# A Mamba scan on four engines: one spread product instead of two, the D term at the end of a unit, and two products later

## The chip, the cores and the metric

The kernel runs on one core of one Trainium2 chip. The metric is the device time of one execution in microseconds (us); the median of three runs of the kernel before is 1322.75 us (1321.11 to 1323.17).

The engines of the core have a queue each and run side by side: TensorE (PE in the rows; PEld is its weight load), VectorE (DVE), ScalarE (ACT), GpSimd (POOL), and SyncE (SP), which issues transfers. They meet only at semaphores. An engine works its queue in order, so an instruction that waits holds up all behind it.

## The reference

The program is one layer: a bidirectional Mamba block, a mixture of eight experts, an RWKV-like block, and the experts again. The change lies in the Mamba block alone. Cut to that:

```python
def _mamba(x, in_proj_w, conv_w, conv_b, x_proj_w, dt_proj_w, dt_proj_b, A_log, D, out_proj_w):
    xi, z = jnp.split(x @ in_proj_w.T, 2, axis=-1)
    xp = jnp.pad(xi, ((0, 0), (D_CONV - 1, 0), (0, 0)))
    xc = _silu(conv_b + sum(xp[:, k:k + l, :] * conv_w[:, k] for k in range(D_CONV)))
    dbl = xc @ x_proj_w.T                        # 8 columns for dt, 16 of B, 16 of C
    dt = softplus(dbl[..., :DT_RANK] @ dt_proj_w.T + dt_proj_b)
    dA = exp(dt[..., None] * -exp(A_log))        # 256 channels x 16 states
    dBu = (dt * xc)[..., None] * Bm[:, :, None, :]
    def step(h, inp):                            # over time
        dA_t, dBu_t, C_t = inp
        h = dA_t * h + dBu_t
        return h, einsum('bdn,bn->bd', h, C_t)
    y = ys.transpose(1, 0, 2) + xc * D
    return (y * _silu(z)) @ out_proj_w.T
```

It runs once over the sequences and once over their mirror, with weights of its own each time. As the kernel is called, there are 16 sequences of 256 tokens with 128 features.

## The kernel before, in words

The Mamba block is a pipeline over 16 units. A unit is two sequences (512 tokens) in one direction, with its 256 inner channels as two halves of 128 partitions. Each unit goes through 16 steps, one for each state n; s is the number of the step over all units (256 of them), and k (or n) its number in the unit. A step is this chain:

- ScalarE computes dA for the two halves (line 799, `act_decay`), three steps ahead, into a ring of four.
- TensorE fills X[s % 2], two banks of PSUM, one for each half of the channels (`pe_input`, one step ahead of the scan). There are two kinds of states. In the "turned" states ScalarE has already scaled a transposed dt·xc by B (line 815), and TensorE turns it back with eight transposes (line 614). In the eight "spread" states (0, 2, 4, 7, 8, 9, 13, 15, and the first steps) TensorE spreads row n of B over all partitions by a bf16 product with a selecting matrix (line 620): the same product twice, once into each bank, since B does not depend on the channel. VectorE then multiplies X by du = dt·xc in place (line 1298).
- VectorE scans (line 1303): h = dA·h + X, along 1024 elements.
- GpSimd multiplies h by C, which a transfer has spread over the partitions (line 970).
- TensorE adds the 16 states in Y, two banks, by eight transposes each (line 637, `pe_sum`), three steps behind the scan (LAG). Ahead of state 0 it waits until ScalarE has taken Y of the unit before away (line 647, `m_yout`), and then starts Y with xc·D: eight products with a diagonal matrix (line 632).

Beside this, the inputs of the next two units and the outputs of the last are worked off by tasks through the two remaining banks, in the order that the table PLAN writes out: a task, the unit it belongs to relative to the current one, and for each of its products the step in which TensorE issues it. `conv` is the four taps of the convolution (line 673), `z` the other half of the input product (668), `xp` B, C and the dt columns (683), `dt` (687), `bT` and `duT` transposes (691, 698), `back` the turned Y (703), `out` the output product (712), `t0` transposes (678). ScalarE or VectorE empties the bank in the step of the task's last product, behind its own work of that step. A task's first product waits until the bank has been emptied of the task two before it. GpSimd has more in steps 2 to 7: it splits B and C into bf16 parts (856 to 865) and computes dt and du (844, 848).

TensorE's queue in step s is: the input of s + 1, the products that PLAN gives this step, the sum of s - 3. The input of s + 1 waits for scan s - 1, because it writes the bank that this scan read. The scan of s waits for its X, its dA, and for the GpSimd product of s - 4 (a ring of four). ScalarE's dA of s + 3 waits for scan s - 1.

## Time and profile before

| | us |
|---|---|
| median of the runs | 1322.75 |
| the profiled execution | 1322.54 |
| its span, first to last instruction | 1320.7 |
| VectorE busy | 1058.5 (80%) |
| TensorE busy | 996.8 (75%) |
| GpSimd busy | 944.3 (71%) |
| ScalarE busy | 865.6 (66%) |

The busy shares are means over stages. The Mamba units run from about 100 to 850 us; the experts and the other block follow, on other instructions. Busy times are sums of rows, which can overlap a little at their ends, and a row's duration is somewhat longer than the distance from its start to the next one's start on a busy engine.

### The profile page before, as it was taken

How to read it: one execution, taken by the hardware profiler on the slowest of the kernel's cores; microseconds unless marked ns; L12 is line 12 of the kernel's file. 1: busy time of each engine (PE TensorE's matmuls, PEld its weight loads, DVE VectorE, ACT ScalarE, POOL GpSimd, SP SyncE). 2: the span in 40 equal slices, each digit the busy share in tenths (PEclk: the TensorE clock that was granted, in tenths of full speed). 3: DMA queues.
4: the chain of work that ended last, by engine and by line, in shares of the span. 5: the costliest groups of instructions: out<-in, count | busy, mean ns of one | idle time of the engine just before them, and what ended most of it. 6: DMA issues, size and time to landing. Idle time of an engine off the chain costs nothing.

```text
span 1320.7 us, 17176 instructions
## 1 busy us (share of the span) xinstructions
PE 996.8 (75%) x6058; PEld 754.4 (57%) x6058; DVE 1058.5 (80%) x1420; ACT 865.6 (66%) x1504; POOL 944.3 (71%) x509
## 2 busy tenths in 40 slices
PE   5789889899899899898898887635364454987472
PEld 2466666666766766776676665634352233666362
DVE  6599999998999999999998999988028998565611
ACT  3799998998998998998998987241223233332130
POOL 3399899898998998998898997957443232334633
PEclk9899999999999999999999988755586866987576
DMA  5224433323422322322322224131121000000115
GB/s 150 73 89 115 127 91 103 129 82 111 122 88 78 93 87 78 94 85 79 95 82 82 88 86 133 39 128 37 61 82 41 0 0 0 1 1 17 41 57 143
DMA packets 76566, 101.92 MB, mean 77 GB/s; under 512 B 7256, under 2 KB 40920, under 8 KB 76096
## 3 DMA queue, kind: packets, MB, share of 16 engines
q1 hardware_dynamic: 73408, 94.46, 23.6%
q0 software_dynamic: 3072, 6.36, 1.4%
q8 instruction: 49, 0.80, 0.2%
q14 instruction: 37, 0.30, 0.1%
HBM read 85.49 MB, written 15.30 MB: 76 GB/s over the span
## 4 chain that ended last, share of the span: by engine, by line
DVE 35%; PE 30%; issue 16%; POOL 9%; ACT 8%; DMA 2%; POOLq 0%; SPq 0%; DVEq 0%; ACTq 0%
DVE r L1303 12%; DVE PS L1298 7%; PE PS L673 4%; PE PS L637 4%; PE PS L614 4%; POOL dispatched L403 3%; DVE rows_out L552 3%; PE PS L683 2%; DVE stats L535 2%; PE PS L393 2%; ACT wo L799 2%; POOL wi L970 2%; PE PS L687 2%; DVE work L1384 2%; PE PS L382 2%
## 5 line engine op out<-in xcount | busy, mean ns | idle before, releaser
L970 POOL TENSOR_TENSOR wi<-r,work 128x1024 f32<-128x1024 f32 x256 | 602.5, 2368 | 85.5 <-DVE r L1303 80.5
L1303 DVE TENSOR_TENSOR_SCAN r<-wo,PS 128x1024 f32<-128x1024 f32 x256 | 576.4, 2279 | 24.9 <-PE PS L614 20.4
L637 PEld LDWEIGHTS PS<-ident,wi 128*128 128x128 f32 x2048 | 238.8, 143 | 81.6 <-issue 68.9
L637 PE MATMUL PS<-ident,wi 128*128 128x128 f32 x2048 | 272.2, 277 | 3.8 <-POOL wi L970 3.8
L815 ACT ACTIVATE work<-work,bT 128x256 f32<-128x256 f32 x508 | 215.3, 496 | 0.2
L799 ACT ACTIVATE wo<-work,acols 128x510 f32<-128x510 f32 x256 | 168.3, 710 | 9.3 <-DVE r L1303 6.9
L614 PE MATMUL PS<-ident,work 128*128 128x128 f32 x1016 | 139.9, 283 | 38.3 <-DVE r L1303 38.3
L799 ACT ACTIVATE wo<-x,acols 128x510 f32<-128x510 f32 x256 | 167.4, 710 | 1.9 <-DVE x L1285 1.3
L614 PEld LDWEIGHTS PS<-ident,work 128*128 128x128 f32 x1016 | 117.8, 145 | 48.0 <-DVE r L1303 47.4
L673 PE MATMUL PS<-xT,w_misc 128*128 128x512 f32 x256 | 121.7, 601 | 1.7 <-ACT xT L572 1.7
L546 POOL TENSOR_TENSOR rstd<-var,minus_half 128x8 f32<-128x8 f32 (+1 forms) x24 | 54.7, 2281 | 95.2 <-DVE var L541 95.2
L620 PE MATMUL PS<-parts,sel 96*128 96x512 bf16 x258 | 79.0, 388 | 30.4 <-DVE r L1303 29.9
L1298 DVE TENSOR_TENSOR PS<-x,PS 128x1024 f32<-128x1024 f32 x65 | 79.0, 1215 | 13.7 <-PE PS L620 12.9
L1298 DVE TENSOR_TENSOR PS<-work,PS 128x1024 f32<-128x1024 f32 x64 | 77.8, 1215 | 5.0 <-PE PS L620 4.4
L403 POOL DMA_INDIRECT dispatched<-rows_out,put_at x64 | 62.2, 972 | 21.4 <-issue 18.5
L673 PEld LDWEIGHTS PS<-xT,w_misc 128*128 128x128 f32 x256 | 48.2, 193 | 43.5 <-issue 34.8
L425 POOL DMA_INDIRECT combined<-work,back_at x32 | 30.7, 961 | 52.1 <-DVE work L519 46.6
L519 DVE TENSOR_SCALAR work<-PS,work 128x128 f32<-128x128 f32 x32 | 9.8, 346 | 51.8 <-PE PS L382 51.8
L371 PE MATMUL PS<-ident,work 128*128 128x128 f32 x32 | 7.8, 426 | 52.4 <-DMA work<-dispatched 52.3
L552 DVE TENSOR_SCALAR rows_out<-x,mv,rstd 128x128 f32<-128x128 f32 x120 | 40.3, 410 | 8.1 <-POOL rstd L546 8.1
L620 PEld LDWEIGHTS PS<-parts,sel 96*128 96x128 bf16 x258 | 21.2, 99 | 44.5 <-DVE r L1303 42.2
L303 ACT ACTIVATE work<-PS,cols 128x512 f32<-128x512 f32 x8 | 6.2, 777 | 60.2 <-PE PS L371 59.9
(191 smaller groups left out, 1716.2 us busy)
## 6 DMA issues: line engine op xcount, KB each, us to landing
work<-c_rows SPq DMA_DIRECT2D x256, 256.0 KB, 3.2
x<-x_in SPq DMA_DIRECT2D x8, 512.0 KB, 5.8
combined<-slots SPq DMA_DIRECT2D x4, 1024.0 KB, 6.0
r<-combined SPq DMA_DIRECT2D x8, 512.0 KB, 6.1
dispatched<-slots SPq DMA_DIRECT2D x2, 1040.0 KB, 7.2
work<-dispatched SPq DMA_DIRECT2D x8, 260.0 KB, 3.5
wi<-wi_in SPq DMA_DIRECT2D x1, 2048.0 KB, 8.6
wo<-wo_in SPq DMA_DIRECT2D x1, 2048.0 KB, 13.1
```

Source lines behind the costliest of these rows:

```text
L403: nc.gpsimd.indirect_dma_start(out=dispatched[f], out_offset=bass.IndirectOffsetOnAxis(ap=put_at[:, j:j + 1], axis=0), in_=rows_out[:, j, ...
L546: nc.gpsimd.tensor_tensor(rstd[:, which, tiles_of(q)], var[:, which, tiles_of(q)], minus_half[:, which], ALU.pow).then_inc(sem(f"{name}_rs ...
L552: last = nc.vector.tensor_scalar(dst[:, j, :], src[:, j, :], mv[:, j, 0:1], rstd[:, which, j:j + 1], ALU.subtract, ALU.mult)
L614: last = nc.tensor.transpose(X[s % 2][:, h, P * i:P * i + P], uT[:, j % U_RING, i, P * h:P * h + P], ident[:])
L620: last = nc.tensor.matmul(X[s % 2][:, h, :], sel[:, n, :], parts[:, u % 2, :], start=True, stop=True)
L637: last = nc.tensor.matmul(y4[:, i, h, :], hC[:, s % RING, UT * h + P * i:UT * h + P * i + P], ident[:], start=False, stop=(n == STATE - 1 ...
L673: last = mm(g2, convw[:, rev, part, P * h:P * h + P], xT[:, seqs, off:off + T], start=(part == 0), stop=(part == TAPS - 1))
L799: last = nc.scalar.activation(seqs_of(dA[:, s % RING, UT * h:UT * h + UT])[:, :, on], seqs_of(dt[u % 2][:, h, :])[:, :, on], ACT.Exp, scal ...
L815: last = nc.scalar.activation(uT[:, j % U_RING, i, :], duT[:, u % 2, i, :], ACT.Copy, scale=bT[:, u % 2, i, n:n + 1])
L970: nc.gpsimd.tensor_tensor(halves_of(hC[:, s % RING]), halves_of(hs[:, s % RING]), Cs[:, s % C_RING, :].rearrange("p (h t) -> p h t", h=1). ...
L1298: nc.vector.tensor_tensor(X[s % 2], du[u % 2], X[s % 2], ALU.mult).then_inc(sem("m_dbu"), 1)
L1303: nc.vector.tensor_tensor_scan(hs[:, s % RING, way], dA[:, s % RING, way], flat(X[s % 2])[:, way], 0.0, ALU.mult, ALU.add).then_inc(sem("m ...
```

## The change

There are four edits.

1. In a spread state TensorE issues the selecting product once, into the first bank of X. VectorE's multiplication reads that bank twice (a broadcast over the halves) and writes both banks. It goes over the halves in falling order, so that the first bank is overwritten last.
2. The eight D products are no longer ahead of state 0. They stand ahead of the sums of states 10 (two), 11 (two) and 12 (four), which TensorE issues in steps 13, 14 and 15. The first transposes of state 0 start the banks. ScalarE's overwriting of xc now waits for the sum of state 12 of that unit instead of state 0.
3. The taps of the convolution of half 0 go to steps 1, 2, 2, 3 instead of 1, 1, 2, 2. ScalarE empties this bank in step 3.
4. The second `z` product goes to step 13 instead of 12.

```diff
-PLAN = [("xp", 1, 0, [0, 0]), ("conv", 2, 0, [1, 1, 2, 2]), ("dt", 1, 0, [4]), ("dt", 1, 1, [5]),
+PLAN = [("xp", 1, 0, [0, 0]), ("conv", 2, 0, [1, 2, 2, 3]), ("dt", 1, 0, [4]), ("dt", 1, 1, [5]),
...
-        ("bT", 1, 0, [10]), ("duT", 1, 0, [10]), ("duT", 1, 1, [11]), ("z", 2, 0, [12]), ("z", 2, 1, [12])]
+        ("bT", 1, 0, [10]), ("duT", 1, 0, [10]), ("duT", 1, 1, [11]), ("z", 2, 0, [12]), ("z", 2, 1, [13])]
...
+D_STATES = {10: (0,), 11: (1,), 12: (2, 3)}
...
-                for h in range(HALVES):
-                    last = nc.tensor.matmul(X[s % 2][:, h, :], sel[:, n, :], parts[:, u % 2, :], start=True, stop=True)
+                last = nc.tensor.matmul(X[s % 2][:, 0, :], sel[:, n, :], parts[:, u % 2, :], start=True, stop=True)
...
-            if n == 0:
-                if u > 0:
-                    pe.wait_ge(sem("m_yout"), u)
-                for i in range(UTILES):
-                    for h in range(HALVES):
-                        nc.tensor.matmul(y4[:, i, h, :], xc[u % 3][:, h, P * i:P * i + P], diagD[:, reverse(u), h, :],
-                                         start=(i % 2 == 0 and h == 0), stop=False)
+            if n == 0 and u > 0:
+                pe.wait_ge(sem("m_yout"), u)
+            for i in D_STATES.get(n, ()):
+                for h in range(HALVES):
+                    nc.tensor.matmul(y4[:, i, h, :], xc[u % 3][:, h, P * i:P * i + P], diagD[:, reverse(u), h, :],
+                                     start=False, stop=False)
...
-                                            ident[:], start=False, stop=(n == STATE - 1 and i % 2 == 1 and h == 1),
-                                            is_transpose=True)
+                                            ident[:], start=(n == 0 and i % 2 == 0 and h == 0),
+                                            stop=(n == STATE - 1 and i % 2 == 1 and h == 1), is_transpose=True)
...
-                    act.wait_ge(sem("m_ysum"), STATE * (v - 3) + 1)
+                    act.wait_ge(sem("m_ysum"), STATE * (v - 3) + max(D_STATES) + 1)
...
-                        nc.vector.tensor_tensor(X[s % 2], du[u % 2], X[s % 2], ALU.mult).then_inc(sem("m_dbu"), 1)
+                        spread = X[s % 2][:, 0:1, :].broadcast_to([P, HALVES, UT])
+                        nc.vector.tensor_tensor(X[s % 2][:, ::-1, :], du[u % 2][:, ::-1, :], spread,
+                                                ALU.mult).then_inc(sem("m_dbu"), 1)
```

TensorE's queue at the beginning of a unit, steps 1 to 4, before. The names are output<-weights,data of the program; 620 and 614 are inputs of a scan, 673 taps, 632 the D products, 637 sums, 687 is dt:

```order
L620 MATMUL PS<-parts,sel 128x512 x2
L673 MATMUL PS<-xT,w_misc 128x512 x2
L637 MATMUL PS<-ident,wi 128x128 x8
L614 MATMUL PS<-ident,work 128x128 x8
L673 MATMUL PS<-xT,w_misc 128x512 x2
L637 MATMUL PS<-ident,wi 128x128 x8
L620 MATMUL PS<-parts,sel 128x512 x2
L632 MATMUL PS<-diagD,x 128x128 x8
L637 MATMUL PS<-ident,wi 128x128 x8
L614 MATMUL PS<-ident,work 128x128 x8
L687 MATMUL PS<-raw,w_misc 128x512
L637 MATMUL PS<-ident,wi 128x128 x8
```

The same stretch of TensorE's queue in the changed kernel, where lines 614 and 620 have become 616 and 621:

```order
L621 MATMUL PS<-parts,sel 128x512
L673 MATMUL PS<-xT,w_misc 128x512
L637 MATMUL PS<-ident,wi 128x128 x8
L616 MATMUL PS<-ident,work 128x128 x8
L673 MATMUL PS<-xT,w_misc 128x512 x2
L637 MATMUL PS<-ident,wi 128x128 x8
L621 MATMUL PS<-parts,sel 128x512
L673 MATMUL PS<-xT,w_misc 128x512
L637 MATMUL PS<-ident,wi 128x128 x8
L616 MATMUL PS<-ident,work 128x128 x8
L687 MATMUL PS<-raw,w_misc 128x512
L637 MATMUL PS<-ident,wi 128x128 x8
```

One tap has left the first of these steps and stands in the third of them, where the eight D products stood; each spread product is there once.

TensorE's queue at the end of a unit, from the input issued in step 12 to the sum of step 15, before (668 is `z`, 678 `t0`, which only some units have):

```order
L620 MATMUL PS<-parts,sel 128x512 x2
L668 MATMUL PS<-xT,w_misc 128x512 x2
L637 MATMUL PS<-ident,wi 128x128 x8
L614 MATMUL PS<-ident,work 128x128 x8
L637 MATMUL PS<-ident,wi 128x128 x8
L620 MATMUL PS<-parts,sel 128x512 x2
L678 MATMUL PS<-ident,rows_out 128x128 x4
L637 MATMUL PS<-ident,wi 128x128 x8
L620 MATMUL PS<-parts,sel 128x512 x2
L637 MATMUL PS<-ident,wi 128x128 x8
```

The same stretch in the changed kernel:

```order
L621 MATMUL PS<-parts,sel 128x512
L668 MATMUL PS<-xT,w_misc 128x512
L637 MATMUL PS<-ident,wi 128x128 x8
L616 MATMUL PS<-ident,work 128x128 x8
L668 MATMUL PS<-xT,w_misc 128x512
L632 MATMUL PS<-diagD,work 128x128 x2
L637 MATMUL PS<-ident,wi 128x128 x8
L621 MATMUL PS<-parts,sel 128x512
L678 MATMUL PS<-ident,rows_out 128x128 x4
L632 MATMUL PS<-diagD,work 128x128 x2
L637 MATMUL PS<-ident,wi 128x128 x8
```

The second `z` has gone behind the next input, and the D products stand in front of sums.

## Rows read from the trace of the kernel before

**Rows 1.** The page: its span, and the busy time, share and instructions of each engine.

```profile
span 1320.7 us, 17176 instructions
PE 996.8 (75%) x6058; PEld 754.4 (57%) x6058; DVE 1058.5 (80%) x1420; ACT 865.6 (66%) x1504; POOL 944.3 (71%) x509
```

**Rows 2.** Waits of VectorE, 100 to 860 us: total, times, longest.

```profile
DVE r L1303 <- PE PS L614: 19.6, 27, 0.9
DVE work L835 <- PE PS L703: 9.2, 14, 0.7
DVE PS L1298 <- PE PS L620: 7.2, 11, 0.7
DVE rows_out L839 <- PE PS L712: 1.9, 1, 1.9
```

**Rows 3.** Busy time of each engine in one pair of units (PE PEld DVE ACT POOL), clock.

```profile
409.70:509.16 99.46, 90.77 (x580) 67.57 (x580) 93.80 (x58) 92.47 (x167) 90.96 (x45) 0.98 0.28 86
```

**Rows 4.** VectorE in order of time: start, duration, line, idle before it and its releaser.

```profile
409.70 1.23 DVE L1298 TENSOR_TENSOR PS<-work,PS 128x1024 f32<-128x1024 f32 x1 [0.74 <-PE PS L620]
...
414.18 2.29 DVE L1303 TENSOR_TENSOR_SCAN r<-wo,PS 128x1024 f32<-128x1024 f32 x1 [0.93 <-PE PS L614]
417.13 2.29 DVE L1303 TENSOR_TENSOR_SCAN r<-wo,PS 128x1024 f32<-128x1024 f32 x1 [0.66 <-PE PS L614]
420.08 1.29 DVE L835 TENSOR_TENSOR work<-PS,work 128x512 f32<-128x512 f32 x2 [0.66 <-PE PS L703]
...
425.98 2.29 DVE L1303 TENSOR_TENSOR_SCAN r<-wo,PS 128x1024 f32<-128x1024 f32 x1
428.18 1.21 DVE L1298 TENSOR_TENSOR PS<-work,PS 128x1024 f32<-128x1024 f32 x1
429.42 8.82 DVE L1303 TENSOR_TENSOR_SCAN r<-wo,PS 128x1024 f32<-128x1024 f32 x4
```

**Rows 5.** TensorE in order of time at the beginning of that unit.

```profile
405.60 1.04 PE L614 MATMUL PS<-ident,work 128*128 128x128 f32 x8
406.48 1.89 PE L673 MATMUL PS<-xT,w_misc 128*128 128x512 f32 x4
408.20 1.03 PE L637 MATMUL PS<-ident,wi 128*128 128x128 f32 x8
409.07 0.60 PE L620 MATMUL PS<-parts,sel 96*128 96x512 bf16 x2
410.35 2.05 PE L632 MATMUL PS<-diagD,x 128*128 128x128 f32 x16 [0.68 <-ACT work L647]
412.24 1.04 PE L637 MATMUL PS<-ident,wi 128*128 128x128 f32 x8
413.11 1.04 PE L614 MATMUL PS<-ident,work 128*128 128x128 f32 x8
414.07 1.12 PE L687 MATMUL PS<-raw,w_misc 8*128 8x512 f32 x2
415.13 1.09 PE L637 MATMUL PS<-ident,wi 128*128 128x128 f32 x8
416.06 1.04 PE L614 MATMUL PS<-ident,work 128*128 128x128 f32 x8
```

**Rows 6.** Groups of lines over the whole trace: busy, mean ns, idle before.

```profile
L1298 DVE TENSOR_TENSOR PS<-x,PS 128x1024 f32<-128x1024 f32 x65 | 79.0, 1215 | 13.7 <-PE PS L620 12.9
L1303 DVE TENSOR_TENSOR_SCAN r<-wo,PS 128x1024 f32<-128x1024 f32 x256 | 576.4, 2279 | 24.9 <-PE PS L614 20.4
L1269 DVE TENSOR_TENSOR w_misc<-w_misc 128x1024 f32<-128x1024 f32 x2 | 2.4, 1216 | 0.0
```

**Rows 7.** Busy time in stretches of 5 us, as rows 3; the clock is third from the end.

```profile
445.00:450.00 5.00, 3.04 (x16) 1.75 (x15) 4.94 (x3) 5.00 (x11) 3.83 (x2) 1.00 0.36 105
495.00:500.00 5.00, 3.18 (x10) 2.17 (x11) 4.89 (x4) 5.00 (x11) 2.99 (x2) 0.71 0.21 78
835.00:840.00 5.00, 2.89 (x23) 2.29 (x22) 4.96 (x4) 0.40 (x1) 5.00 (x3) 1.00 0.00 0
```

**Rows 8.** TensorE around the low clock: one xp task, and transposes at either clock.

```profile
498.40 2.92 PE L683 MATMUL PS<-x,w_misc 128*104 128x512 f32 x4
...
832.83 1.04 PE L637 MATMUL PS<-ident,wi 128*128 128x128 f32 x8
833.70 0.60 PE L620 MATMUL PS<-parts,sel 96*128 96x512 bf16 x2
...
848.51 1.97 PE L637 MATMUL PS<-ident,wi 128*128 128x128 f32 x8 [0.34 <-POOL wi L970]
```

## The prediction

> **What bounds the kernel now.** I read the page's busy shares first, then VectorE's waits in the stage that the change touches, then one pair of units in order of time, on VectorE and beside it on TensorE. The shares [rows 1] say only that no engine is full over the whole span, since three stages are averaged. The stage of the units is another matter. In a pair of units of 99.46 us VectorE is busy for 93.80, ScalarE for 92.47, GpSimd for 90.96 and TensorE for 90.77 [rows 3]. Four engines stand within 3 us of each other, so what counts is who waits for whom. VectorE's waits from 100 to 860 us are short and all for TensorE [rows 2]: 19.6 us ahead of scans for the transposes of line 614, 9.2 ahead of the back products for line 703, 7.2 ahead of the multiplications for line 620, and one of 1.9 for an output product. The first three make 36.0 us over 16 units, some 2.3 in each.
>
> The order of time shows that they are one event per unit. The multiplication of state 4 waits 0.74, scan 5 waits 0.93, scan 6 0.66 and the back product 0.66 [rows 4], in sum 2.99. After that VectorE runs without a gap. Beside it TensorE has nothing but work [rows 5]. I take its prices there from start to start. Eight transposes 0.88 (405.60 to 406.48). Two taps 1.72 (406.48 to 408.20), so one tap 0.86. A sum 0.87 (408.20 to 409.07). The wait for line 647 is 0.68 and ends at 410.35. D products 1.89 (410.35 to 412.24). A dt product 1.06 (414.07 to 415.13). TensorE comes late out of the steps with taps and D, and VectorE meets this lateness as the four waits. So the bound in the stage is VectorE, with a hole of 2 to 3 us a unit that TensorE makes.
>
> **The change, part by part.** VectorE's own pace is read from the same rows: a scan 2.19 (8.82 us for four, less the overhang; 425.98 to 428.18 gives 2.20), a multiplication 1.24 (428.18 to 429.42) [rows 4]. So a turned step is 2.20 and a spread step 3.44.
>
> Halved spread product. Two bf16 products last 0.60 us [rows 5], 0.43 to 0.44 from start to start, as 833.70 follows on 832.83 and the next sum at 0.44. One saves 0.22. It stands in steps 1, 3, 6, 7, 8, 12, 14 and 15 of TensorE's queue. By itself it shortens the stretch before the hole by 0.44 of the 2.99.
>
> VectorE's multiplication keeps 1024 elements, one input in PSUM and one in SBUF. What is new is that the input steps back to the same 512 elements, that it reads one bank and writes another in its first half, and that the halves run downwards. None of this stands in the trace of an instruction with these operands. The nearest rows: line 1269 reads a broadcast input from SBUF and takes 1216 ns against 1215 for line 1298, and scans of the mirrored units run backwards at the mean of 2279 [rows 6]. Its bound on the good side is zero: the SBUF row of equal size is no faster. On the bad side I take the scan's 2279, which is 1.06 more. I take 1215, the nearest row, so zero.
>
> D products moved. Steps 1 to 3 lose 1.89. Steps 13 and 14 gain 0.47 each, and step 15 0.94 (1.89 / 8 = 0.236 each). All of it stands in front of a sum that is not wanted at once.
>
> Taps. Step 1 loses one tap (0.86), and step 3 gains it. In step 3 it stands where TensorE waited for line 647, so it fills that wait: 0.22 + 0.86 = 1.08 against 1.28 between the spread product and 410.35.
>
> Now the ledger of a unit's first steps: TensorE's work against the time from one scan's end to the next.
> Step 0: transposes 0.88, xp 1.72, sum 0.87 = 3.47, against 3.44.
> Step 1: 0.22 + 0.86 + 0.87 = 1.95 (was 3.03), against 2.20.
> Step 2: 3.47 against 3.44.
> Step 3: 0.22 + 0.86 + 0.2 of wait + 0.87 = 2.15 (was 0.44 + 0.84 + 1.89 + 0.87 = 4.04), against 2.20.
> Step 4: 0.96 + 1.06 + 0.93 = 2.95, against 3.44.
> Step 5: 2.95 against 2.20.
> To the end of step 5 this is 16.9 us against 16.9, where it was 3.47 + 3.03 + 3.47 + 4.04 + 2.95 + 2.95 = 19.9. The difference of 3.0 is the hole that the rows show. TensorE also has leeway: an input is issued when scan s - 1 ends, and is wanted only when scan s has ended, 2.2 us later, while it takes 1.04. So the lateness of 0.7 that step 5 leaves is invisible. I expect all four waits gone.
>
> The end of a unit. Step 12 is 0.22 + 0.86 + 0.87 = 1.95 of 2.20; 13 is 0.88 + 0.86 + 0.47 + 0.87 = 3.08 of 3.44; 14 is 0.22 + 0.47 + 0.87 = 1.56 of 2.20, and 2.0 with the transposes of t0; 15 is 0.22 + 0.94 + 0.87 = 2.03 of 3.44. The D products are hidden in TensorE's idle time there, and cost nothing. The later z is wanted by ScalarE only behind a table load and a Silu, so nothing waits.
>
> The added wait. The overwriting of xc now waits for the sum of state 12, issued in step 15, and it comes in step 3 of the next unit. It is met long before. What is new on ScalarE is that the convolution's bank is emptied behind dA and the scaling of step 3. Behind it in ScalarE's queue stand dA of step 7 and dt, and dt of half 1 on TensorE waits for this bank. By the prices above TensorE comes to that product in step 5, about 3 us after ScalarE has emptied the bank.
>
> What is late next. With the waits out, the pair of [rows 3] is 99.46 less VectorE's waits of 5.5 in it (2.99 in the one unit, the rest in the other) = 94.0. ScalarE has 92.5 of work in it and GpSimd 91.0. Both still fit, ScalarE with 1.5 us to spare over two units. They run three and four steps ahead or behind, so I expect few stalls, but not none: I put back 2 us over the stage.
>
> The clock. TensorE's granted clock is 1.00 at 445 us and 0.71 at 495 to 500 [rows 7], so part of that stretch ran at the lower level of 1.2 GHz instead of 2.4. There an xp task took 2.92 instead of 1.89 (the same four records as the 1.89 of the taps, [rows 5, 8]). Before the fall TensorE had stood idle for most of steps 13 to 15. The D products and z now fill that place, so the fall may go away, and with it the 0.74 in one unit of each pair; that is inside the 36.0 already.
>
> The Trainium skill, "TensorE: Matmul & The Clock Gate", section "Part 4: PE-mode transpose", says that transpose-mode work doesn't count as busy for the clock, which would speak against a change that takes true products out of steps 1 to 8. This trace does not agree: at 835 to 840 us TensorE has almost only transposes and stays at 1.00 [rows 7]. By that rule the low clock would be met more often than I take it, and the result would go towards the second rival below.
>
> The sum. The span of 1320.7 [rows 1] has 1.8 us around it in the profiled execution of 1322.54, and the median of the runs, 1322.75, lies 0.2 from it. Of the 36.0 us I leave out 0.5 that falls in the last unit, where GpSimd and not VectorE ends last. So 1322.5 - 35.5 + 2 = 1289.0 us. The likeliest case's own range is 1284 (all 38 us of waits and a calmer clock) to 1295.
>
> **The rivals.**
>
> First, half a gain. ScalarE or GpSimd becomes late in the same steps, since all four engines stand within 3 us in a pair [rows 3]. For it: ScalarE is busy without a gap from step 6 to step 2 of the next unit. Against it: there is still slack, and the rings are three and four deep. Half of 35.5 is lost: 1322.5 - 18 = 1305.
>
> Second, slower, by the clock. With 129 spread products gone (28 us) and the rest spread thin, TensorE falls to the low level in steps 3 to 6 of every unit. At that level a sum takes 1.97 instead of 1.04 [rows 8]. Steps 4 to 6 hold 2.95 + 2.95 + 1.96 = 7.9 us, so 5 us of them at half speed cost 5 more, less some 1.5 of leeway: 3.5 in each of 15 units = 52, and 1289 + 52 = 1341. It makes the kernel slower from 2.4 us a unit on (35.5 / 15). Against it: TensorE's longest idle times were at the end of the units and are being filled, and at 445 to 450 us it was busy for 3.04 of 5 and kept the clock [rows 7].
>
> Third, slower, by the multiplication. If rereading one bank of PSUM makes an element cost as in the scan, 129 × 1.06 = 137 us are added on the engine that bounds: 1426. From 35.5 / 129 = 0.27 us each on, the gain is gone. For it there is only that no row has this pattern; against it, line 1269.
>
> Fourth, nothing happens: the hole is not TensorE's queue but something that the rows name wrongly, and it stays: 1322.
>
> **How the numbers follow.** My forecast has 0.73, half a gain 0.13, the clock 0.06, the multiplication 0.05, nothing 0.03. All within 0.2% (2.6 us, about what a measurement of this kernel can tell from no change) is the last one. Faster by more is the first two and a milder form of the third and fourth: 0.88. Slower is 0.09. The range goes from 1283 to 1302: the forecast's own range, and most of the way to the half gain.
>
> **What would show it.** In VectorE's waits for lines 616, 621 and 703, 36 us should become under 4. The distance of two units should be about 94 instead of 99.5 us. The multiplication should stay at 1215 ns. The D products should stand in gaps, with no wait for line 647 in front of them, and the clock at the end of the units should stay at 1.00. I am wrong if VectorE now waits for dA (line 799) or GpSimd's product, if the multiplication has grown, or if the granted clock in steps 3 to 8 is under 0.9.

## The result and the profile after

The changed kernel is faster: 1281.68 us median (1280.73 to 1282.65, four runs) against 1321.93 (1318.47 to 1323.17, four runs) of the kernel before, ratio 0.9696 (95% interval 0.9681 to 0.9711). The forecast was 1289.0 with a range from 1283 to 1302. The direction and the mechanism held, but the gain was 40 us and not 34, and the time lies 1.3 us under the range.

The page of the changed kernel, as [rows 1]:

```profile
span 1280.8 us, 16933 instructions
PE 960.0 (75%) x5929; PEld 733.7 (57%) x5929; DVE 1052.4 (82%) x1420; ACT 859.5 (67%) x1504; POOL 941.5 (74%) x509
```

VectorE's largest waits in the changed kernel from 90 to 860 us (waiting line, releaser, total, times, longest), which answer to [rows 2]; lines 614 and 620 are now 616 and 621, and the scan and the multiplication are 1306 and 1300:

```profile
DVE rows_out L839 <- PE PS L712: 6.0, 2, 3.9
DVE shift L1324 <- POOL rstd L548: 1.7, 1, 1.7
DVE PS L1300 <- PE PS L621: 1.2, 2, 1.0
DVE work L835 <- PE PS L703: 0.9, 2, 0.4
DVE r L1306 <- PE PS L616: 0.6, 1, 0.6
```

The 36.0 us in 52 waits for lines 614, 620 and 703 have become 2.7 us in five. They stand in the second unit and in the last one. From the third unit to the fourteenth VectorE has no wait. (The 6.0 holds 3.9 us that belong to the chain behind the last unit, which the kernel before has too; its window in [rows 2] ends ahead of it.)

VectorE in order of time in the changed kernel, at the places of [rows 4] (start, duration, line, and the idle time before it, if any):

```profile
445.39 1.26 DVE L835 TENSOR_TENSOR work<-PS,x 128x512 f32<-128x512 f32 x2
446.57 1.22 DVE L1300 TENSOR_TENSOR PS<-x,PS 128x1024 f32<-128x1024 f32 x1
...
492.93 1.26 DVE L835 TENSOR_TENSOR work<-PS,work 128x512 f32<-128x512 f32 x2
...
719.96 6.64 DVE L1306 TENSOR_TENSOR_SCAN r<-wo,PS 128x1024 f32<-128x1024 f32 x3
726.52 1.26 DVE L835 TENSOR_TENSOR work<-PS,x 128x512 f32<-128x512 f32 x2
```

Three scans and the back products behind them stand without a gap, where two of the scans and the back products had waited. From one back product to that of the next unit it is now 47.53 us for a unit in which VectorE also adds an output (line 839) and makes four short resets (the MEMSETs of line 1309, now 1312), and 46.18 for one without. For the kernel before the same distances were 51.14 and 48.32 in the middle of the stage, and 50.0 for some of the second kind.

The groups of the multiplication (busy, mean ns, idle before), as [rows 6]:

```profile
L1300 DVE TENSOR_TENSOR PS<-x,PS 128x1024 f32<-128x1024 f32 x65 | 78.8, 1213 | 10.5 <-PE PS L621 9.8
L1300 DVE TENSOR_TENSOR PS<-work,PS 128x1024 f32<-128x1024 f32 x64 | 77.6, 1212 | 1.5 <-PE PS L621 1.2 <-issue 0.3
```

Reading one bank twice, across banks and downwards, costs what the plain form did.

TensorE at the beginning of a unit, which answers to [rows 5], and then at its end. Each fp32 product that is not a transpose counts as two records here, so the x8 of line 632 are four D products:

```profile
386.86 1.89 PE L673 MATMUL PS<-xT,w_misc 128*128 128x512 f32 x4
388.58 1.03 PE L637 MATMUL PS<-ident,wi 128*128 128x128 f32 x8
389.45 0.38 PE L621 MATMUL PS<-parts,sel 96*128 96x512 bf16 x1
389.67 1.02 PE L673 MATMUL PS<-xT,w_misc 128*128 128x512 f32 x2
390.73 1.09 PE L637 MATMUL PS<-ident,wi 128*128 128x128 f32 x8
...
395.00 1.09 PE L616 MATMUL PS<-ident,work 128*128 128x128 f32 x8 [0.23 <-DVE r L1306]
...
423.04 0.39 PE L621 MATMUL PS<-parts,sel 96*128 96x512 bf16 x1 [0.43 <-DVE r L1306]
423.26 1.06 PE L632 MATMUL PS<-diagD,x 128*128 128x128 f32 x8
424.16 1.04 PE L637 MATMUL PS<-ident,wi 128*128 128x128 f32 x8
```

Step 3 runs from 389.45 to 391.66, 2.21 us where the ledger had 2.15. TensorE now waits for VectorE in step 5, where it had come late, and also in step 15. The last three rows are step 15 with its four D products, which stands behind the stretch that the second queue at a unit's end shows above.

Where the 40 us went: the statistics behind the last scan begin at 844.73 us before and at 804.42 after, 40.3 earlier, and the first multiplication begins at 42.15 in both. So all of it is in the units, the first of which begins there and not at 100 us. What comes behind is no shorter (476.0 and 476.4 us of span).

```profile
844.73 1.62 DVE L535 BATCH_NORM_STATS2 stats<-rows_out 128x6 f32<-128x128 f32 x8
```

```profile
804.42 1.62 DVE L537 BATCH_NORM_STATS2 stats<-rows_out 128x6 f32<-128x128 f32 x8
```

I call this start of the statistics the end of the stage. It is the sharper measure for the experiments: what lies behind it took from 470.6 to 476.8 us over the fourteen profiled kernels, though all but one are the same there, so a span can be off by 6 us for reasons that no edit in the units has.

The end of the stage is not exact either. The multiplication behind VectorE's last long wait in the first unit begins at 56.11 us before, at 56.38 in the changed kernel, and between 55.36 and 59.38 over the fourteen; kernels with the same first unit differ by up to 3.2. Part of that is made up later. By the first back products they lie between 116.9 and 120.9 us (118.74 before, 117.51 changed). So a difference of 1 to 2 us between two stage ends says little by itself. The lengths of units are the sharpest measure: from the third unit on, most units of one kind agree within 0.02 us in a kernel whose clock stays up.

### The profile page after: what moved, and what is told of

It reads as the page before. It is cut to its first block, busy times and chain, and to the rows that moved or that the text cites. A ratio compares the mean times of both kernels' runs of the same rounds, so it can differ in the third digit from the quotient of the medians.

```text
span 1280.8 us, 16933 instructions
## 1 busy us (share of the span) xinstructions
PE 960.0 (75%) x5929; PEld 733.7 (57%) x5929; DVE 1052.4 (82%) x1420; ACT 859.5 (67%) x1504; POOL 941.5 (74%) x509
## 4 chain that ended last, share of the span: by engine, by line
DVE 39%; PE 22%; issue 19%; ACT 10%; POOL 8%; DMA 2%; POOLq 0%; DVEq 0%; SPq 0%; ACTq 0%
DVE r L1306 15%; DVE PS L1300 6%; ACT wo L799 4%; PE PS L673 3%; POOL dispatched L405 3%; ACT work L815 3%; PE PS L637 3%; DVE rows_out L554 3%; PE PS L616 2%; DVE stats L537 2%; PE PS L395 2%; DVE work L1387 2%; PE PS L384 2%; PE PS L1221 2%; POOL rstd L548 2%
## 5 line engine op out<-in xcount | busy, mean ns | idle before, releaser
L637 PEld LDWEIGHTS PS<-ident,wi 128*128 128x128 f32 x2048 | 234.3, 141 | 84.2 <-issue 66.3
L616 PEld LDWEIGHTS PS<-ident,work 128*128 128x128 f32 x1016 | 112.6, 142 | 56.2 <-DVE r L1306 54.8
L673 PE MATMUL PS<-xT,w_misc 128*128 128x512 f32 x256 | 124.9, 605 | 1.9 <-ACT xT L574 1.7
L1300 DVE TENSOR_TENSOR PS<-x,PS 128x1024 f32<-128x1024 f32 x65 | 78.8, 1213 | 10.5 <-PE PS L621 9.8
L1300 DVE TENSOR_TENSOR PS<-work,PS 128x1024 f32<-128x1024 f32 x64 | 77.6, 1212 | 1.5 <-PE PS L621 1.2
L621 PE MATMUL PS<-parts,sel 96*128 96x512 bf16 x129 | 50.4, 392 | 30.5 <-DVE r L1306 30.4
L554 DVE TENSOR_SCALAR rows_out<-x,mv,rstd 128x128 f32<-128x128 f32 x120 | 40.3, 413 | 8.1 <-POOL rstd L548 8.1
L328 PE MATMUL PS<-ident,rows_out 128*128 128x128 f32 x64 | 14.5, 390 | 40.1 <-DVE rows_out L554 28.4
```

What stands on the lines that cost most here:

```text
L554: last = nc.vector.tensor_scalar(dst[:, j, :], src[:, j, :], mv[:, j, 0:1], rstd[:, which, j:j + 1], ALU.subtract, ALU.mult)
L616: last = nc.tensor.transpose(X[s % 2][:, h, P * i:P * i + P], uT[:, j % U_RING, i, P * h:P * h + P], ident[:])
L621: last = nc.tensor.matmul(X[s % 2][:, 0, :], sel[:, n, :], parts[:, u % 2, :], start=True, stop=True)
L637: last = nc.tensor.matmul(y4[:, i, h, :], hC[:, s % RING, UT * h + P * i:UT * h + P * i + P], ident[:], start=(n == 0 and i % 2 == 0 and h ...
L673: last = mm(g2, convw[:, rev, part, P * h:P * h + P], xT[:, seqs, off:off + T], start=(part == 0), stop=(part == TAPS - 1))
L1300: nc.vector.tensor_tensor(X[s % 2][:, ::-1, :], du[u % 2][:, ::-1, :], spread, ALU.mult).then_inc(sem("m_dbu"), 1)
```

## The experiments

Two questions were open. Which of the four edits carries the gain, and by which way? And where do the 5 to 6 us come from that the waits didn't account for?

The theory: TensorE's lateness in steps 0 to 5 makes the hole in VectorE's queue, so an edit is worth the time it takes out of these steps. The rivals: one of the edits acts everywhere (the halved product in all eight spread steps), or work that is only moved changes nothing. Later a second part was added, the clock at the end of a unit.

The results in one table. The stage's end and the length of a unit (with output and resets / without) are from the profiled executions, and the clock is the mean granted clock from 120 to 710 us. A length stands for the middle of the stage; where the clock falls in some units and not in others, single units differ from it by up to 1.7 us.

| kernel | ratio (95% interval) | stage ends | units | clock |
|---|---|---|---|---|
| before | 1 | 844.7 | 51.14 / 48.32 or 50.0 | 0.97 |
| changed | 0.9696 (0.9681 to 0.9711) | 804.4 | 47.53 / 46.18 | 1.00 |
| edit 1 alone | 0.9962 (0.9946 to 0.9978) | 839.3 | 50.7 / 47.9 | 0.97 |
| edit 2 alone | 0.9703 (0.9684 to 0.9722) | 808.1 | 47.77 / 46.49 | 1.00 |
| edit 3 alone | 0.9910 (0.9890 to 0.9929) | 836.5 | 50.3 / 48.9 | 0.97 |
| edit 4 alone | 0.9989 (0.9971 to 1.0007) | 846.1 | 51.15 / 48.32 | 0.97 |
| changed, no edit 1 | 0.9683 (0.9665 to 0.9701) | 804.2 | 47.53 / 46.17 | 1.00 |
| changed, no edit 2 | 0.9864 (0.9849 to 0.9880) | 830.7 | 49.85 / 48.6 | 0.97 |
| changed, no edit 3 | 0.9679 (0.9661 to 0.9698) | 806.3 | 47.53 / 46.17 | 1.00 |
| before, fill at the end | 0.9889 (0.9858 to 0.9920) | 833.3 | 49.61 / 48.32 | 1.00 |
| before, no D term | 0.9732 (0.9701 to 0.9763) | 816.3 | 47.78 / 47.8 | 0.98 |
| changed, dose in step 3 | 0.9730 (0.9699 to 0.9761) | 813.5 | 48.23 / 46.88 | 1.00 |
| changed, last units filled | 0.9652 (0.9639 to 0.9666) | 802.2 | 47.53 / 46.17 | 1.00 |
| changed, units and tail filled | 0.9653 (0.9628 to 0.9679) | 803.2 | 47.53 / 46.18 | 1.00 |

### Each edit alone

Edit 1 alone, edit 2 alone, edit 3 alone and edit 4 alone are the parts of the diff shown above, each put into the kernel before.

> The kernel before with edit 1 alone: one spread product, read twice by VectorE. Theory of the lateness (TensorE comes late out of steps 0 to 5 and VectorE's four waits are that lateness, so an edit is worth what it takes out of these steps ahead of the wait for line 647, in 15 units): 0.22 us in step 1, and what is saved in step 3 turns into a longer wait for line 647; 3 to 7 us faster, and the multiplication stays at 1.21 us. Rival, that the halved product is the main part because it acts in all eight spread steps: 129 x 0.22 = 28 us faster. Rival, that the new operands cost VectorE: slower.

Measured: 0.9962, 5 us, within the expected 3 to 7. The halved product is not what carries the gain.

> The kernel before with edit 2 alone: the D products ahead of the sums of states 10 to 12. Theory of the lateness: 1.89 us leave step 3, of a hole of 2 to 3 us a unit, so 24 to 32 us faster, and one or two short waits a unit stay behind. A second claim goes with it: each wait of VectorE costs its idle time in the rows and 0.1 us more, because two scans without a wait between them overlap by 0.1 us in the rows (2.29 long, 2.19 apart); so the time should fall by the idle time that goes plus 0.1 for each wait that goes. Rival, that the products only change places and cost the same in steps 13 to 15: within 3 us of before.

Measured: 0.9703, 39 us, far more than the expected 24 to 32. The interval overlaps that of the whole change, and the stage ends 36.6 us earlier of the 40.3. VectorE's waits from 95 to 860 us in this kernel:

```profile
DVE rows_out L839 <- PE PS L712: 4.8, 2, 3.9
DVE r L1303 <- PE PS L615: 1.5, 1, 1.5
DVE work L835 <- PE PS L703: 1.2, 6, 0.2
```

Those are its waits for TensorE. All that is left of the hole is 0.2 us ahead of the back products, in every second unit. The D products took 1.89 us a unit, and the hole in the unit of [rows 4] was 2.99. So something else went with them, or had been in the 2.99. Both experiments on the clock below are about this.

The second claim, that each wait costs 0.1 us more than its idle time, came out. From the multiplication behind the long wait of the first unit (56.11 us before, 59.30 here) to the end of the stage it was 788.6 us and is 748.8, so 39.8 less. Over the same stretch VectorE's listed idle time fell by 35.5 us in 47 waits. The other 4.3 are 0.09 a wait.

> The kernel before with edit 3 alone: taps in steps 1, 2, 2, 3. Theory of the lateness: one tap of 0.86 us leaves step 1, and in step 3 it fills the wait for line 647, so 0.86 in 14 units where TensorE is late there: 8 to 14 us faster. Rival, that a product moved from one late step to another late step is worth nothing: within 3 us of before.

Measured: 0.991, 12 us, within the expected 8 to 14; by the stage's end 8.2.

> The kernel before with edit 4 alone: the second z in step 13. Theory of the lateness: it takes nothing out of steps 0 to 5, so within 2 us of before, unless it keeps TensorE busy enough at a unit's end that the granted clock no longer falls there in every second unit; then the 0.74 wait ahead of the multiplication of state 4 and 0.4 of scan 5's wait go in 7 units, up to 8 us faster. Rival, that z matters by itself: over 5 us with the fall of the clock still there.

Measured: 0.9989, no difference that can be told. The clock still falls at the ends of units (0.83 at 495 to 500 us, where it was 0.71 in [rows 7]), and the units are as long as before. The stage ends 1.3 us later because the second unit's back product came 1.45 later (120.19 against 118.74).

Alone, the four make 5.4 + 36.6 + 8.2 - 1.3 = 48.9 us by the stage's end, and together 40.3. They draw on the same hole.

### The changed kernel with one edit taken back

> The changed kernel without edit 1: two spread products again. Theory of the lateness: step 5 leaves 0.7 us of lateness where 1.1 are free, and 0.22 in step 1 and in step 3 come on top; 0 to 4 us slower than the changed kernel, so 1281 to 1286. Rival, that the halving carries the gain: 1300 or more.

Measured: 0.9683 against 0.9696 for the changed kernel, and the stage ends at 804.2 against 804.4. With the other edits in, halving the product is worth nothing.

> The changed kernel without edit 2: the D products ahead of state 0 again. Theory of the lateness: 1.89 us more in step 3 and the wait for line 647 in front of it, less some 0.4 free, in 15 units, and 0.1 for each of some 3 waits a unit: 20 to 28 us slower than the changed kernel, 1301 to 1310. Rival, that the other edits have made room for it: under 1290.

Measured: 1304.85 us, as expected (1301 to 1310). Waits are back in each unit, here in two of them. So is the low clock at the units' ends (0.70 at 390 to 395 us, 0.68 at 440 to 445), so this run takes back both of what edit 2 does:

```profile
406.68 2.29 DVE L1307 TENSOR_TENSOR_SCAN r<-wo,PS 128x1024 f32<-128x1024 f32 x1 [0.89 <-PE PS L616]
409.62 2.29 DVE L1307 TENSOR_TENSOR_SCAN r<-wo,PS 128x1024 f32<-128x1024 f32 x1 [0.66 <-PE PS L616]
412.36 1.29 DVE L836 TENSOR_TENSOR work<-PS,work 128x512 f32<-128x512 f32 x2 [0.45 <-PE PS L704]
455.38 2.29 DVE L1307 TENSOR_TENSOR_SCAN r<-wo,PS 128x1024 f32<-128x1024 f32 x1 [0.94 <-PE PS L616]
```

> The changed kernel without edit 3: taps in steps 1, 1, 2, 2 again. Theory of the lateness: step 1 has 0.86 more and the wait for line 647 is empty again, so step 3 ends as late as with the tap in it plus up to 0.8: 0 to 8 us slower than the changed kernel, 1281 to 1290. Rival, that it is needed for nothing once the D products are gone: within 1 us.

Measured: 0.9679, no difference that can be told in the time; the stage ends 1.9 us later, by one unit near its end (48.55 us long, where it had 46.18). So edit 2 is needed, and edits 1 and 3, each by itself, are spare room. Without 1, 3 and 4 at once (edit 2 alone) a unit is 0.3 us longer and the stage 3.7. Taking back edit 4 by itself was not tried.

### The clock at the end of a unit

The kernel before with TensorE kept at work in steps 14 and 15, its first steps untouched:

```diff
-                for h in range(HALVES):
-                    last = nc.tensor.matmul(X[s % 2][:, h, :], sel[:, n, :], parts[:, u % 2, :], start=True, stop=True)
+                for _ in range({15: 2, 0: 4}.get(n, 1) if s >= AHEAD else 1):
+                    for h in range(HALVES):
+                        last = nc.tensor.matmul(X[s % 2][:, h, :], sel[:, n, :], parts[:, u % 2, :], start=True, stop=True)
```

> The kernel before, with the spread products that TensorE issues in step 14 given twice and those of step 15 four times (the same values into the same banks), so that TensorE works at the end of every unit as the moved D products make it work there, and steps 0 to 5 stay as they are. Theory of the two parts (the moved D products gave 1.89 us a unit in step 3, and beside that kept TensorE's clock from falling at the unit's end; a unit met by the fall takes some 1.6 us more): all units now take the 48.3 us of the undisturbed ones (49.6 for those that also add an output and reset), and the stage ends 8 to 12 us earlier. Rival, that the clock at the unit's end costs nothing, as its delay is hidden: within 2 us of before. Rival, that more work on a late engine costs time: slower.

Measured: 0.9889, 15 us faster (11 to 19 by the interval); the stage ends 11.5 us earlier, where 8 to 12 were expected. Its first back products come 2.2 us later than before (120.93 against 118.74), and from there nine units are shorter by 1.4 to 1.7 us each, 13.7 together. It does nothing but add 122 useless products of 0.216 us, 26 us of TensorE's time, and it is faster. Up to the last three, every unit now has the length of an undisturbed one, 48.32 or 49.61. VectorE in one unit of this kernel:

```profile
408.82 2.29 DVE L1304 TENSOR_TENSOR_SCAN r<-wo,PS 128x1024 f32<-128x1024 f32 x1 [0.43 <-PE PS L614]
411.76 2.29 DVE L1304 TENSOR_TENSOR_SCAN r<-wo,PS 128x1024 f32<-128x1024 f32 x1 [0.66 <-PE PS L614]
414.71 1.29 DVE L836 TENSOR_TENSOR work<-PS,work 128x512 f32<-128x512 f32 x2 [0.66 <-PE PS L704]
```

Of the four waits of [rows 4] the first, 0.74 ahead of the multiplication, has gone, and the second is 0.43 instead of 0.93. So this part of the hole was the low clock: 1.24 us in rows and 1.53 in the length of the unit (51.14 - 49.61). The rest, 0.43 + 0.66 + 0.66, is the D products. That fits edit 2 alone: 48.32 - 46.49 = 1.83 and 49.61 - 47.77 = 1.84 a unit, against the 1.89 that the D products take.

The granted clock and busy times of the stage (PE, PEld, DVE, ACT, POOL; the clock is third from the end), first before, then changed, then this kernel:

```profile
120.00:710.00 590.00, 537.48 (x3399) 397.30 (x3396) 554.37 (x338) 544.41 (x979) 536.05 (x259) 0.97 0.31 94
```

```profile
120.00:710.00 590.00, 545.71 (x3556) 410.35 (x3555) 585.01 (x358) 576.28 (x1047) 570.46 (x276) 1.00 0.34 100
```

```profile
120.00:710.00 590.00, 556.95 (x3593) 410.25 (x3591) 563.16 (x346) 555.96 (x999) 547.55 (x267) 1.00 0.31 96
```

A mean of 0.97 looks harmless. It costs a quarter to a third of what there was to gain, because the low clock falls just ahead of the steps in which TensorE is already late: it is granted at the end of a unit, and the xp task of step 0 runs in it [rows 8]. Before the fall TensorE was not idle for most of steps 13 to 15, as the prediction has it: from 488.14 to 496.82 us its waits were 0.76, 0.24 and 2.10, some 3.1 of 8.7.

The other side of it is the D term left out, with nothing put at the unit's end. The diff takes the loop with line 632 out of `pe_sum` and gives the first transposes of state 0 the start of the banks.

> The kernel before with the term xc times D left out altogether, so its output lacks it; nothing else is changed. Theory of the two parts: the 1.89 us of step 3 go, but the end of the unit stays as empty as before and the clock goes on falling there: units of 46.5 us where it does not, of 49 to 50 where it does, and the stage ends 24 to 30 us earlier, which is less than the 36.6 of moving the products. Rival, that only the work in step 3 counts: 36 us or more earlier, as when the products were moved.

Measured: 0.9732, and the stage ends 28.5 us earlier (24 to 30 expected). Doing less work leaves the stage longer than doing all of it elsewhere (36.6). The intervals of the two ratios overlap, so this rests on the units: 47.8 here, where edit 2 alone has 46.49, in every second one, and 10.0 us over all of them. So the clock is worth 13.7 us with the D products in place and 10.0 with them gone. The two groups of waits in the units that remain, from 95 to 860 us:

```profile
DVE PS L1293 <- PE PS L620: 5.5, 8, 0.7
DVE work L830 <- PE PS L698: 4.8, 8, 0.6
```

The lengths of the units were not what I had written. I had expected 46.5 us where the clock holds, and 49 to 50 where it falls. From about the fourth unit to the twelfth they are all 47.8 (47.77 to 47.92), since the fall has moved to the ends of the other units (the clock is 0.72 at 430 to 435 us). The sum came out in the expected range all the same, 1.9 us of it by an earlier start of the units (116.86 against 118.74).

### A dose in step 3

The changed kernel with the product of state 4 given nine times (`for _ in range(9 if n == 4 else 1)` ahead of it), 1.73 us more in step 3 and the clock unharmed.

> The changed kernel with the spread product of state 4, which TensorE issues in step 3, given nine times (8 x 0.216 = 1.73 us more there, the same values). Theory of the lateness: what counts is TensorE's time in steps 0 to 5 and not which products stand there; the wait for line 647 takes 0.2 of it, some 0.5 to 0.8 are free, so a hole of 0.7 to 1.2 us a unit with 0.1 more for each of up to three waits: the stage ends 12 to 20 us later than that of the changed kernel, with the clock at 1.00 at the ends of units. Rival, that the D products in front of the sum were dear for another reason (the start of the banks, the wait for line 647): under 5 us.

Measured: the stage ends 9.1 us later, under the expected 12 to 20. Each unit is 0.70 longer (46.88 against 46.18, and 48.23 against 47.53). The ratio is only 0.0034 higher, with intervals that overlap. So it is TensorE's time in step 3 that counts, whatever products it is made of, and 1.73 - 0.70 = 1.03 us of it a unit is free in the changed kernel. I had taken 0.5 to 0.8. The place where it shows is the same as ever, step 3 with its nine products and then a transposing input that follows without a pause:

```profile
392.98 2.11 PE L622 MATMUL PS<-parts,sel 96*128 96x512 bf16 x9
394.93 1.02 PE L674 MATMUL PS<-xT,w_misc 128*128 128x512 f32 x2
395.79 1.03 PE L638 MATMUL PS<-ident,wi 128*128 128x128 f32 x8
396.66 1.04 PE L616 MATMUL PS<-ident,work 128*128 128x128 f32 x8
```

### Filling the last units, and the tail

In the last two units there is no convolution, and TensorE has little to do. The changed kernel with each spread product five times from the fifteenth unit on:

```diff
-                last = nc.tensor.matmul(X[s % 2][:, 0, :], sel[:, n, :], parts[:, u % 2, :], start=True, stop=True)
+                for _ in range(5 if u >= UNITS - 2 else 1):
+                    last = nc.tensor.matmul(X[s % 2][:, 0, :], sel[:, n, :], parts[:, u % 2, :], start=True, stop=True)
```

> The changed kernel with every spread product of the last two units issued five times into the same bank (the same values), to see what the low clock costs there. In these units TensorE has no convolution and its clock falls; VectorE waits 2.03 us for an output product of line 712. Theory of the clock: with more work the clock stays up, the 2.03 falls to under 0.5, and the time by 1 to 3 us. Rival, that the wait is due to the order of the queue: no change. Rival, that the added products make TensorE late: slower.

Measured: 1277.03 us, ratio 0.9652 (0.9639 to 0.9666), the shortest of all the medians, and its interval lies under that of the changed kernel. The wait of 2.03 us for the output product is gone, the unit that held it is 47.91 us long instead of 50.02, and the stage ends 2.2 us earlier than in the changed kernel. The rest of the difference, some 3 us, lies behind the units, where the two kernels are the same and where spans scatter by as much; I don't claim it. The first row is the changed kernel's, the second this one's:

```profile
735.00:740.00 5.00, 5.00 (x25) 5.00 (x25) 3.10 (x2) 3.79 (x8) 5.00 (x3) 0.50 0.17 54
```

```profile
730.00:740.00 10.00, 7.11 (x58) 5.92 (x56) 9.93 (x7) 8.77 (x18) 10.00 (x5) 1.00 0.26 73
```

> The changed kernel with every spread product of the last three units issued five times, and behind the last scan products into a bank that nobody reads, wherever TensorE would wait (5 ahead of each of the last three sums, 5 ahead of the last back products, 14 ahead of the last output products). Theory of the clock: the last sum, back and output products run at the full clock; the last L712 takes 1.9 instead of 3.75 us, L703 1.0 instead of 1.94, VectorE's last wait for it 2 instead of 3.9, so 2 to 4 us less than the version that only fills the last two units (1277.0): 1273 to 1275. Rival, that the chain at the end goes through GpSimd's rstd and not through TensorE: no change against 1277. Rival, that the idle products delay: over 1278.

Measured: 1277.99 us, no gain over filling the units alone. Its runs spread from 1275.40 to 1280.27, and the profile is of one of 1279.88. The chain at the end, TensorE first and then VectorE:

```profile
810.55 1.06 PE L704 MATMUL PS<-ident,work 128*128 128x128 f32 x8
811.46 3.19 PE L1155 MATMUL PS<-parts,sel 96*128 96x512 bf16 x14
818.79 3.75 PE L713 MATMUL PS<-w_misc,work 128*128 128x128 f32 x16 [4.14 <-DVE work L836]
```

```profile
805.50 6.89 DVE L542 TENSOR_SCALAR var<-mv 128x8 f32<-128x8 f32 x1
812.26 0.16 DVE L543 TENSOR_SCALAR var<-mv 128x8 f32<-128x8 f32 x1
```

The back products did run at the full clock (1.06 instead of 1.94). But VectorE came to them 3.5 us later than in the kernel before this one (817.36 against 813.85). By then the fourteen products were through, TensorE had been idle for 4.14 us, and the output products again took 3.75. Of the 3.5 us, 1.0 is the later end of the stage, and the rest is one VectorE instruction over eight elements that lasted 6.89 us; see the last section. So this kernel settles nothing about the tail.

## Why the prediction was right and where it was wrong

**What bounds the stage.** Right. VectorE sets the pace, TensorE made the hole, and VectorE now runs through without a gap from the third unit to the fourteenth.

**The multiplication at no cost.** Right, 1213 and 1212 ns against 1215.

**The D products hidden at the end of a unit, the later z, the new wait for xc.** Right. None of them shows as a wait of VectorE.

**The ledger of steps 0 to 5.** It gave the right direction and the wrong shares. It set 19.9 us of TensorE's work against 16.9, and let edits 1, 2 and 3 together take out the 3.0. In fact edit 2 alone does nearly all. Two things were wrong in it. It took the unit of [rows 4] for the common one, though part of its hole came from the low clock of the steps before: an undisturbed unit is 48.32 us long, 2.15 over what it takes without waits. And the 1.1 us of leeway, which I named, wasn't put into the sum; the dose shows 1.03. That its 3.0 met the 2.99 of the rows was luck: leeway left out on one side, and the low clock's part counted in on the other. 3.0 less 1.03 is near the 2.15 of an undisturbed unit, and of these 1.83 went with the D products alone.

**Waits taken for time.** This is the step of the sum that failed, with the 2 us put back (below). I took the 35.5 us of idle time in VectorE's rows as what there was to gain, and the stage became 40.3 us shorter. The rows name the idle time from the end of one row to the start of the next. Without a wait two scans overlap in the rows: 2.29 long and 2.20 apart. Scan 6 waited for 0.66, and it stands 2.95 behind scan 5, which is 0.75 more than 2.20 [rows 4]. Over the whole stage, VectorE's listed idle time fell from 39.4 us in 56 waits to 5.1 in 7, so by 34.3, and the stage by 40.3. The missing 6.0 over 49 waits is 0.12 each: 0.09 is this overlap, and the rest may lie in waits too short to be listed. One is in the kernel before at 502.66, where the multiplication stands 4.52 behind a pair of scans that takes 4.38 elsewhere. Nearly the same comes out from the multiplication at 56 us on, 40.6 against 34.3, or 0.13 a wait. Waits should have been priced by the distance between starts: one unit of each kind is 51.14 + 48.32 = 99.46, against 47.53 + 46.18 = 93.71 without a wait.

**The pair of 94.0 us.** It came out (93.71), but by two errors that cancelled. The 5.5 us of waits of the window were 0.7 too many, since a wait of 0.74 stood at either end of it, and each true wait was worth 0.1 more.

**The 2 us put back for new stalls.** There were 2.1 us in the second unit, but the kernel before had 2.0 there, and none came in the units from the third to the fourteenth. ScalarE and GpSimd fitted. That term should have been zero. It and the 5 us of the term before put the forecast 7 us too high, and made the lower end of the range, which counted idle time alone, too narrow.

**The clock.** The trace showed it, and the forecast had it inside the waits, rightly. It was priced only by the 0.74 of one wait in every second unit, where the whole is 1.4 to 1.7 us in a unit that meets it, and 10.0 to 13.7 us in all. The clock at the ends of units did stay at 1.00. The rule of the Trainium skill that transposes don't count for the clock ("TensorE: Matmul & The Clock Gate", section "Part 4: PE-mode transpose") spoke for more low clock than there was. The experiments don't test it, as every kernel that kept the clock had both kinds of work at the end of its units. The trace of the kernel before speaks against it in one more place than the row at 835 us. There the clock rose on transposes: it is 0.50 from 795 to 800 us and 1.00 from 801 to 802, and from 794.72 to 801.10 TensorE had nothing but transposes (lines 637 and 614).

**The rivals.** Half a gain through ScalarE or GpSimd: no wait for line 799 or 970 appeared. The low clock in steps 3 to 6: its mean was 1.00 from 120 to 710 us. The multiplication: no change. Nothing: no.

## What to carry to other kernels

Price a wait by the distance between the starts of the waiting rows, with and without it, and not by the idle time in brackets. Look for places where an engine is late and others, not far away, where it idles: moving 1.9 us from the one to the other paid twice here, and useless products put into the idle place alone were worth 11 to 15 us. When several edits aim at the same hole, run the largest alone; here it gave 36.6 of 40.3 us, and either of two others could be taken back without loss.

## What the runs showed of the hardware that was not expected

TensorE's low clock was granted where it idled, but paid for in the busy stretch that followed. In the kernel before, TensorE was idle for 2.10 us up to 496.82; the transposes there took 1.78 instead of 1.04 and the xp task 2.92 instead of 1.89, and VectorE's wait came at 509.16. The mean clock of the stage went from 0.97 to 1.00 in the filled kernel, and each unit met by the low clock became 1.4 to 1.7 us shorter.

One VectorE instruction over 8 elements a partition (the variance behind the last scan) takes 0.17 us when GpSimd idles. In the kernel before it took 1.43 us and the one behind it 2.39, in the changed kernel 1.31 and 2.39, and in the kernel with the filled tail 6.89 us. The filler isn't the reason, as the same instruction took 6.15 us in the kernel before with the fill at the units' ends, whose tail is untouched. GpSimd was then multiplying and adding tiles of 128x1024 with two inputs in SBUF, one behind the other:

```profile
800.54 7.00 POOL L971 TENSOR_TENSOR wi<-r,work 128x1024 f32<-128x1024 f32 x3
807.48 4.69 POOL L956 TENSOR_TENSOR x<-x,rows 128x1024 f32<-128x1024 f32 x2
812.10 0.25 POOL L987 COPY rows_out<-route 128x32 f32<-128x32 f32 x1
```

The VectorE row goes from 805.50 to 812.39 and ends behind the last of them. In the changed kernel the row of 1.31 us ends at 808.06, where a GpSimd product ends too (801.05 + 6.98 = 808.03). The Trainium skill says in "SBUF — State Buffer", section "Who interferes with whom", that VectorE and GpSimd share a pair of ports as an exclusive lock, which one of them holds for a whole instruction while the other is blocked, and names `tensor_scalar`, the operation of this row, among those that can be caught. The rows of the changed kernel fit that. The row of 6.89 fits it only if GpSimd kept the ports over the ends of two of its instructions, at 807.54 and halfway through the pair that starts at 807.48. No run took GpSimd's work away, so the cause is not shown, nor why it was 1.3 us in one kernel and 6.9 in another.
